# A recommendation tower on one core: eleven one-hot tables, and other pauses between gathers

## The edit

An eleventh table (25) becomes a one-hot table, so fifteen are gathered, in groups of 4, 4, 4 and 3. GpSimd waits behind each second group, in all tiles, until all rows of that group have landed; before, it waited behind each second group in tiles 0 and 1 and behind each group in tiles 2 and 3, and never for the group's last gather. Six groups (the first tile's four and two of the second) instead of four are transposed among the one-hot tables, into the early banks, and the first Gram product waits until the last of these is copied. The eleventh table stands alone in its pair of slots.

```diff
-ONEHOT = [1, 6, 7, 10, 13, 15, 16, 21, 22, 24]
+ONEHOT = [1, 6, 7, 10, 13, 15, 16, 21, 22, 24, 25]
...
-GROUPS = [list(range(g, g + GROUP)) for g in (NG - GROUP, *range(0, NG - GROUP, GROUP))]
+GROUPS = [list(range(g, min(g + GROUP, NG - GROUP) if g < NG - GROUP else NG)) for g in (NG - GROUP, *range(0, NG - GROUP, GROUP))]
...
-GROUP_BEHIND = {1: 1, 3: 1, 5: 1, 7: 1}
+GROUP_BEHIND = {1: 1, 3: 1, 5: 1, 7: 1, 8: 1, 9: 1}
+EARLY_GROUPS = sum(GROUP_BEHIND.values())
...
-SHORT_RUNS_FROM = 2
...
-        if i % 2:
+        if i % 2 or i == NOH - 1:
             steps.append(("pair", i // 2))
...
-    steps += gram(0, 0) + take(2) + gram(0, 1) + take(1) + gram(0, 2) + take(1) + gram(0, 3) + [("sum",)]
+    steps += gram(0, 0) + take(1) + gram(0, 1) + take(1) + gram(0, 2) + gram(0, 3) + [("sum",)]
...
 def early_group(s):
-    return s[0] == "group" and s[1] == 0
+    return s[0] == "group" and s[1] * len(GROUPS) + s[2] < EARLY_GROUPS
...
-                    if t >= SHORT_RUNS_FROM or g % 2:
+                    if g % 2:
                         pool.wait_ge(rows_in[t][g], 16 * (len(group) - 1))
+                        pool.wait_ge(last_row_in[t][g], 16)
...
+                    if n == 0:
+
+                        wait_evicted("scalar", [s for s in EVICTIONS["scalar"] if early_group(s)][-1])
```

More of the change, by code:

```diff
@@ L163 @@
 USE = {s: n for n, s in enumerate(USES)}
-LAST_PAIR = ("pair", NOH // 2 - 1)
+LAST_PAIR = ("pair", (NOH - 1) // 2)
 LAST_GROUP = ("group", LATE_TILE, len(GROUPS) - 1)
@@ L197, in plan_banks @@
         if early_group(s):
-            bank_of[s] = ("early", s[2] % 2)
+            bank_of[s] = ("early", (s[1] * len(GROUPS) + s[2]) % 2)
         else:
@@ L423, in pair_slots @@
             first = 2 * s[1]
+            both = min(2, NOH - first)
             n = slice(first_tile * P, (first_tile + tiles) * P)
-            return (xT[:, first_tile:first_tile + tiles, :, :, first:first + 2].rearrange("p t q j s -> p (t q j) s"),
-                    bank[s[1] % (RING // 2)][:, :, n].rearrange("p s n -> p n s"))
+            return (xT[:, first_tile:first_tile + tiles, :, :, first:first + both].rearrange("p t q j s -> p (t q j) s"),
+                    bank[s[1] % (RING // 2)][:, 0:both, n].rearrange("p s n -> p n s"))
         def group_slots(s, first_quad, quads):
@@ L436, in group_slots @@
                 yield (xT[:, t, first_quad:first_quad + quads, :, s0:s0 + n].rearrange("p q j s -> p (q j) s"),
-                       bank_at(s).rearrange("p (s n) -> p n s", s=n)[:, 4 * first_quad:4 * (first_quad + quads), :])
+                       bank_at(s)[:, 0:n * P].rearrange("p (s n) -> p n s", s=n)[:, 4 * first_quad:4 * (first_quad + quads), :])
         def hidden(s):
@@ L515, in _ @@
                 elif s[0] == "pair":
-                    act.wait_ge(bank_full, USE[("onehot", 2 * s[1] + 1)] + 1)
+                    act.wait_ge(bank_full, USE[("onehot", min(2 * s[1] + 1, NOH - 1))] + 1)
                     dst, src = pair_slots(s, 0, TILES // 2 if s == LAST_PAIR else TILES)
```

## The program it belongs to

```python
e = jnp.stack([tbl_0[ids[:, 0]], ..., tbl_25[ids[:, 25]]], axis=1)       # 512 x 26 x 128
combined = jnp.concatenate([dense[:, None, :], e], axis=1)
interactions = jnp.einsum('bfd,bgd->bfg', combined, combined)
z = jnp.concatenate([dense, interactions[:, iu, ju]], axis=1)            # iu, ju: upper triangle
h = jnp.concatenate([z, dense], axis=1)
h = jnp.maximum(h @ W_top1 + b_top1, 0.0)
h = jnp.maximum(h @ W_top2 + b_top2, 0.0)
y = h @ W_top3
```

## The kernel as it stood

| | |
|---|---|
| median of three runs | 145.28 us (145.06 to 146.32) |
| the profiled execution, its own time | 144.83 us |
| its span | 143.0 us |
| TensorE busy | 107.0 us (75%) |
| VectorE, ScalarE busy | 73.0 us, 65.8 us |
| GpSimd busy | 66.6 us |
| chain of waits: TensorE | 58% |
| chain of waits: another core or an unknown queue | 29% |

### Profiler output for the unedited kernel

One profiled execution on the slowest core, in us unless ns is written; L12 is line 12 of the kernel. 1 busy time (PEld: TensorE's weight loads), 2 busy tenths in 40 slices (PEclk: granted clock), 3 DMA queues, 4 the chain that ended last, 5 costly groups with the idle time before them and its releaser, 6 DMA issues.

```text
span 143.0 us, 2351 instructions
## 1 busy us (share of the span) xinstructions
PE 107.0 (75%) x927; PEld 86.5 (60%) x927; DVE 73.0 (51%) x126; ACT 65.8 (46%) x131; POOL 66.6 (47%) x72
## 2 busy tenths in 40 slices
PE   5999999999999989353432332224989999999591
PEld 4787778777787767132222122114988899998580
DVE  1799999999999811010001000002986478336612
ACT  4599999999998515020000100001864146124410
POOL 4774787478848757767667667760000000000000
PEclk9999999999999999955555555555799999999999
DMA  4899586767669921211122112210000000000000
GB/s 80 311 331 303 150 239 147 194 229 248 249 168 360 339 62 37 55 48 48 37 57 55 42 49 55 55 44 11 7 0 0 5 0 5 0 0 5 0 0 1
DMA packets 6262, 14.39 MB, mean 101 GB/s; under 512 B 1886, under 2 KB 2146, under 8 KB 6252
## 3 DMA queue, kind: packets, MB, share of 16 engines
q1 hardware_dynamic: 4184, 10.03, 21.5%
q0 software_dynamic: 2048, 4.20, 11.3%
q10 hardware_dynamic: 20, 0.02, 0.0%
HBM read 14.24 MB, written 0.00 MB: 100 GB/s over the span
## 4 chain that ended last, share of the span: by engine, by line
PE 58%; another core or an unknown queue 29%; DVE 6%; ACT 5%; issue 1%; POOL 0%; POOLq 0%; DVEq 0%; ACTq 0%
PE bank L666 27%; PE bank L707 8%; PE gram L689 6%; PE bank L719 4%; PE gram L649 4%; PE bank L705 3%; ACT xT L521 2%; PE bank L677 2%; PE gram L677 2%; PE bank L654 2%; ACT pairs L497 1%; DVE pairs L578 1%; DVE stage L565 1%; PE bank L636 1%
## 5 line engine op out<-in xcount | busy, mean ns | idle before, releaser
L375 POOL DMA_INDIRECT gath<-in_tbl,idx x48 | 50.7, 1056 | 22.3 <-issue 12.2
L689 PE MATMUL gram<-xT 128*64 128x54 f32 x512 | 27.9, 241 | 28.4 <-issue 27.7
L689 PEld LDWEIGHTS gram<-xT 128*64 128x64 f32 x512 | 23.2, 153 | 33.8 <-issue 32.6
L666 PE MATMUL bank<-onehot,parts 128*128 128x512 f32 x160 | 40.0, 404 | 0.0
L552 DVE TENSOR_TENSOR onehot<-gram,row 128x1536 fp32r<-128x1536 f32 x20 | 34.3, 1748 | 1.7 <-PE gram L649 1.7
L666 PEld LDWEIGHTS bank<-onehot,parts 128*128 128x128 f32 x160 | 30.1, 193 | 7.3 <-issue 1.1
L565 DVE COPY_PREDICATED stage<-overlaid,gram 128x192 f32<-128x192 int32 x16 | 6.0, 373 | 47.6 <-ACT stage L488 40.1
L488 ACT COPY stage<-gram 128x192 f32<-128x192 f32 x16 | 5.1, 318 | 47.7 <-remote 37.0
L375 POOL DMA_INDIRECT table<-in_tbl,idx x16 | 15.1, 943 | 6.0 <-issue 3.7
L707 PE MATMUL bank<-pairs,wp 128*128 128x128 f32 x96 | 13.3, 275 | 0.0
L478 ACT ACTIVATE onehot<-distance 128x512 fp32r<-128x512 f32 x20 | 12.6, 632 | 0.6
(11 more groups left out here) (42 smaller groups left out, 69.7 us busy)
## 6 DMA issues: line engine op xcount, KB each, us to landing
table<-in_tbl SPq DMA_DIRECT2D x10, 512.0 KB, 3.7
ids_bc<-in_ids_rows SPq DMA_DIRECT2D x8, 256.0 KB, 4.4
gath<-in_tbl,idx POOLq DMA_INDIRECT x48
wp<-in_w_pairs SPq DMA_DIRECT2D x1, 768.0 KB
w_sb<-in_w SPq DMA_DIRECT2D x1, 512.0 KB
dense_qj<-in_dense_qj SPq DMA_DIRECT2D x1, 256.0 KB
denseT<-in_dense_t SPq DMA_DIRECT2D x1, 256.0 KB
wd<-in_w_dense_a SPq DMA_DIRECT2D x1, 256.0 KB
```

Of the source, the lines that this page charges most:

```text
L375: nc.gpsimd.indirect_dma_start(gathered(t, s), None, tables[GATHERED[s]], bass.IndirectOffsetOnAxis(idx[:, t * TABLES + GATHERED[s]:t * TA ...
L666: last = nc.tensor.matmul(dst, parts[:, i % 2, part, c * DIM:(c + 1) * DIM], onehot[:, i % 2, c, :], start=(c == 0 and part == 0), stop=(c ...
L689: last = nc.tensor.matmul(gram[u // 2][64 * half:64 * half + 64, u % 2, q * 2 * FEATURES:(q + 1) * 2 * FEATURES], items, items[:, :, 0:FEA ...
```

## Forecast, written ahead of the run

The prediction took TensorE's first Gram products, slowed by gathers in flight, as the bound. Gathers landed near 99.5 us plus 30 us remaining gave 129.5 us of span, plus 2.3 us in timed runs: 132 us, range 119 to 147.

## On the chip

The kernel now needs 6.9% less time.

| | before | after |
|---|---|---|
| median | 145.63 us (145.06 to 149.0, 10 runs) | 135.49 us (134.91 to 139.01, 10 runs) |
| profiled execution, its own time | 144.83 us | 139.11 us |
| its span | 143.0 us | 137.3 us |

The ratio is 0.9315, 95% interval 0.9273 to 0.9357: the kernel became 6.9% faster. The profiled execution of the changed kernel was a slower one, 3.6 us above the median, so its late times are late by some microseconds and small differences in it are not read.

A forecast was written before the change was run, and what follows sets the result against it.

The forecast's parts named there:

- Tied to gathers in flight: TensorE's first Gram products: units of 32 records wait 13.57 and 18.38 us, against 1.15 us, because gathers are in flight.
- What a full stop gives: At GpSimd's pauses: each lets TensorE run freely for about 2 us, so one to two Gram units pass.
- The rival: At GpSimd's pauses: relief needs 3 us, two-microsecond pauses give none, the added one-hot stays, 147 us; slower given 0.22.
- When the gathers end: GpSimd's gathers: pauses add 9 us, dropped ones return 2, four fewer gathers save 5.0; end near 97.5 us.
- The rest behind the gathers: After rows land near 99.5 us: TensorE stands in the third tile's Gram products, with 30 us remaining.
- The eleventh table: Ahead of the Gram products: one more one-hot table adds 3.85 us of matmuls and removes four gathers, 5.0 us.

## Looking back

### Why the prediction was right

**The main cause.** A run of GpSimd's gathers brings TensorE's Gram products nearly to a halt: in 41.7 us of it the kernel before passed 73 matmuls, where 32 pass in 1.15 us at full pace. The change lets GpSimd stop until nothing is in flight, and around each stop TensorE catches up: 359 matmuls in the same 41.7 us, and 135.5 us instead of 145.6 us in all. With only the wait for the last gather's rows taken out of the changed kernel it took 146.25 us, beside 146.8 us of the kernel before, so nearly all of the gain was gone. Without the gathers of the last two tiles the kernel before took 104.9 us instead of 146.8 us, and with rows brought to the same places by plain transfers 107.1 us.

**Tied to gathers in flight (right).** The prediction read the long waits for Gram units, 13.6 and 18.4 us against 1.15 us at full pace, as an effect of gathers and not of the units' arithmetic. Leaving the gathers of the last two tiles out showed it: four units in a row at 1.1 us. The profile gave two hints beforehand: full pace came back only 3 us after the last gather, and a stop of 1.09 us with one gather still landing brought nothing. One reading was loose: the quick unit at 52.44 us, said to have passed while gathers were being issued, lay in a stop of GpSimd from 52.24 to 53.61 us. The next one, at 54.53 us, did pass beside new gathers, in 1.14 us, since the slowing does not set in at once.

**What a full stop gives (right, somewhat small).** In the forecast, two free microseconds and one to two units of 32 records came with each stop. In the changed kernel the stop that began at 68.84 us gave 69 records in 3.9 us, and the next 41 in 2.5 us, which were all that were left of that tile. The free time is longer than the stop of 2.3 us, since TensorE was free 1.7 us after the run's last gather and crawled again only 3.2 us after the next run began. The rival, that relief needs 3 us of quiet and stops of two give none, did not hold.

**When the gathers end (mis-sized).** This term went wrong: seven pauses were given about 1.3 us more each, 9 us in all, less 2 us for the dropped ones, and 5 us for four gathers fewer, so the last gather was put at 97.5 us. It ended at 104.7 us in the profile of the changed kernel, an execution 3.6 us above the median. In a kernel with the same pauses and as many gathers but ten one-hot tables, profiled at 135.85 us, it ended at 101.6 us; so the term came out 4 to 7 us short. In the changed kernel GpSimd's waits between the runs of gathers sum to 25.2 us (3.69 + 3.53 + 5.40 + 3.69 + 2.34 + 4.17 + 2.41) instead of 11.2 us, 14.0 us more, not 7. Over 7 us of that lies in the first three, at 3.5 to 5.4 us each against 1.6 to 1.9 us before: there the one-hot tables are loaded at the same time (228 GB/s over the first 52 us), and a last row is late by more than one gather interval. In the quiet stretch a stop is 2.3 to 2.4 us, but for one of 4.2 us that stays unexplained.

**The rest behind the gathers (right).** TensorE was expected in the middle of the third tile's Gram products when the last rows land, with 30 us to go. It was there, with 50 of 128 records left, and 31.2 us remained. The time came out at 135.5 us for 132 because the gathers ended late, not because the mechanism was another; no second error of that size hid the first.

**The eleventh table (right sign, small size).** The prediction put its 3.85 us of matmuls before the Gram products, and 5.0 us of gathers against it. With the tables and without the pauses the kernel took 145.94 us, as before: its last gather ended 2.0 us sooner (93.7 instead of 95.7 us), but when TensorE ran freely again 165 Gram records of the first two tiles were left, instead of 110. With the pauses and without the eleventh table it gained 4.7 us on the kernel before (142.1 against 146.8 us), and with four gathers left out besides 10.5 us (135.0 against 145.5 us, on another chip). So the four gathers were worth some 5.8 us once the pauses were there, and the added matmuls cost nothing that shows: that last kernel, with ten one-hot tables, the pauses and as many gathers as the changed one, took 135.03 us beside its 135.49 us.

**What holds TensorE up (open).** The Trainium skill, "SBUF — State Buffer", section "Who interferes with whom", gives TensorE read ports of its own and says that a DMA never contends with a compute engine. The plain transfers agree with it (units at 1.1 us beside 73 to 108 GB/s). The gathers do not (73 matmuls in 41.7 us beside 48 GB/s), and the measurement decides, though no run shows that a port is the place. By what path the gathering holds TensorE up stays open: the runs show that it is neither the Gram stream alone nor the bytes, but GpSimd's issuing, its queue and the scattered reads were not taken apart.

The Trainium skill, "DMA: Bandwidth & Descriptors", section "Anatomy of one DMA — SWDGE (gpsimd) path", puts a fixed cost of about 2.0 us on a DMA issued from GpSimd. The stops of 2.3 to 2.4 us in the quiet stretch are near it; those of 3.5 to 5.4 us beside the table loads, and one of 4.2 us in the quiet stretch, are longer.

### What to carry to other kernels

A producer that runs "in the background" can hold up the engine it feeds: where an engine's dense stream turns into short bursts with idle time put down to issue, take the background work out once, and see what the stream does alone. If the two must share the time, let them take turns with full stops, since here short stops, of 0.5 to 1.1 us with one transfer left in flight, were paid for and freed nothing. And once turns were taken, the background work's own length was back on the critical path, so that removing four gathers paid some 5.8 us; before, removing them paid nothing.

### What the runs showed of the hardware

**Gathers against plain transfers.** Sixteen tables' rows for two tiles, brought by GpSimd's gathers, cost the kernel 41.9 us (146.8 against 104.9 us); as plain transfers from SyncE about 2 us (107.1 against 104.9 us, one run each, on two chips). The slowing ends 1.3 to 1.7 us after the last gather's end in the changed kernel, 3.0 us in the kernel before.

**How the slowing sets in.** It follows a number of matmuls more closely than a time. Behind the three late stops of the changed kernel TensorE's first gap came 3.2, 6.9 and 3.1 us after gathers began again, and by then 61, 44 and 57 matmuls had passed; with the new pauses in the kernel before it was 3.9, 4.8 and 6.6 us, and 65, 60 and 63 matmuls. The long times are those in which TensorE had the longer products of the layers and the transposes to do. One-hot products, of 0.24 us each, were not held up in that way: from 17 to 26 us TensorE was busy without a gap in the changed kernel and passed 40 matmuls at a granted clock of 1.00, beside seven gathers. What it is that lasts for some 60 matmuls, no run shows.

**The clock follows, it does not lead.** In the kernel before, the gaps between TensorE's records begin at 56.8 us, and the granted clock stays at 1.00 until 60 us; over the whole crawl it was 0.54 on average, that is mostly the lower level (1.2 GHz). And half the clock is a factor of two: with the new pauses alone, a unit of 32 records took 1.96 us at a granted 0.50, against 1.14 us at full clock, and not the 13 to 18 us of the crawl.

**Records and completions.** In the timeline of the kernel before, the 32 records of the third unit begin at 56.19 us and end at 62.6 us, yet ScalarE's copy of that unit, which by the program waits for nothing but the unit's products, starts 13.8 us later:

```profile
62.14 0.48 PE L689 MATMUL gram<-xT 128*64 128x54 f32 x3 [0.95 <-issue]
...
76.38 0.32 ACT L488 COPY stage<-gram 128x192 f32<-128x192 f32 x1 [13.59 <-remote]
```

Each time that ScalarE copies a unit in that stretch (at 60.75, 76.38 and 98.88 us), some 20 to 30 matmuls behind the unit have already begun. This fits records that stand ahead of the products' completion, but no run shows it directly. In such a stretch the time of a product is better read from who waits for it than from TensorE's own records.
